# Edge attention, its feed-forward and the second experts layer: one program in ten node blocks in place of three stages

## What was changed

The stages `stage_feed_forward` and `stage_experts1` go. `stage_attention` does their work in ten blocks of 256 nodes, each in ten segments, and a segment of each live block is put behind every attention slot on every engine; a block starts when the groups that hold its nodes have been stored. Slots 0 to 85 are attention slots. Block b has its first segment behind slot 18 + 8b, so block 9 has its ten segments after the last attention slot. The group's one-hots and the softmax masks are made in the stage before, stored in DRAM and loaded; `x` and `u`, which have the biases added, go through DRAM too. In the attention stage, keys are added and multiplied in place in the gathered ring, queries have one PSUM buffer in place of two, the sums have one in place of two, and the scaling of the scores moves from VectorE to ScalarE.

```diff
-RING1 = 8
-LAG = SGG + 2
+LAG = SGG + 3
+SLOTS = NG + LAG
-INS = 3
+INS = 2
+RINGC = 9
+BC = 2
+CB = BC * P
+NC = NP // CB
...
 # stage_sums_experts, VectorE
+                def spots(i):
+                    dve.wait_ge(db_got[i % 2], 16 * (i // 2 + 1))
...
+                    nc.vector.tensor_scalar(ohT[:, i % 2, :], db[:, i % 2, :], g.qnode[:, 0:1], None, ALU.is_equal).then_inc(s.ohT_ready, 1)
...
                 def group(i):
                     if i + 2 < NG and i >= 1:
                         windows_of(i + 2)
+                    spots(i)
...
+                def add_biases(b):
...
+                    nc.vector.tensor_tensor(xb, xb, g.bb[:, :].unsqueeze(1).to_broadcast([P, BT, D]), ALU.add)
+                    nc.vector.tensor_tensor(ub, ub, g.ab[:, :].unsqueeze(1).to_broadcast([P, BT, D]), ALU.add).then_inc(s.biased, 1)
...
 # stage_sums_experts, SyncE
+                            if 1 <= b < NG - 2:
+                                keep_windows(b + 2)
+                            keep_spots(b)
+                            if b + 2 < NG:
+                                load_nodes(b + 2)
+                            for n in pair(b - 1):
+                                keep_masks(n)
...
+SEGMENTS = (
+    (("att", 0),),
+    (("wo", 0),),
+    (("turnN", 0), ("f", 0), ("f", 1), ("y", 0), ("f", 2), ("y", 1)),
+    (("f", 3), ("y", 2), ("f", 4), ("y", 3), ("f", 5), ("y", 4)),
+    (("f", 6), ("y", 5), ("f", 7), ("y", 6), ("y", 7), ("norm", 0)),
+    (("turnX", 0), ("A", 0), ("logits", 0), ("A", 1)),
+    (("mix", 0), ("A", 2), ("C", 0), ("A", 3)),
+    (("C", 1), ("A", 4), ("C", 2)),
+    (("A", 5), ("C", 3), ("A", 6), ("C", 4)),
+    (("A", 7), ("C", 5), ("C", 6), ("C", 7), ("out", 0)))
+
+def order1(slots):
+    start = [(NG // NC + 1) * (b + 1) + LAG + 2 if slots else 8 * b + 1 for b in range(NC)]
+    out = []
+    for i in range(start[-1] + 1 + len(SEGMENTS)):
+        for b in range(NC):
+            if i == start[b] - 1:
+                out.append(("load", b, min(max(i - LAG, 0), NG)))
+        if i < slots:
+            out += [("slotA", i, 0), ("slotB", i, 0)]
+        for b in range(NC):
+            if 0 <= i - 1 - start[b] < len(SEGMENTS):
+                out += [(what, b, e) for what, e in SEGMENTS[i - 1 - start[b]]]
+    return out
...
-def stage_attention(nc, d, g):
+def stage_attention(nc, d, g, redo):
...
-        psQ = m.ps("psQ", [P, 2, TP, D])
+        psQ = m.ps("psQ", [P, TP, D])
-        psG = m.ps("psG", [P, 2, 512])
+        psG = m.ps("psG", [P, 512])
+        psR = m.ps("psR", [P, 3, 512])
...
-                    nc.vector.scalar_tensor_tensor(out=heads(i), in0=heads(i), scalar=DH ** -0.5,
+                    for t in range(TP):
+                        sc = S[:, i // SGG % 2, i % SGG * TP + t, :]
+                        ins = nc.scalar.activation(sc, sc, ACT.Identity, scale=g.ews[:, i * TP + t:i * TP + t + 1])
...
 # stage_attention, VectorE: slot(i) with add, multiply, reduce, weigh and the softmax steps, then
+                    for what, b, e in order:
+                        if what == "slotA":
+                            slot(b)
+                        if what == "att":
+                            attention(b)
+                        if what == "wo":
+                            after_attention(b)
+                        if what == "norm":
+                            finish(b)
+                        if what == "logits":
+                            gates(b)
+                        if what == "mix":
+                            mix(b)
+                        if what == "C":
+                            sum_expert(b, e)
...
 # stage_attention, TensorE
                 def queries(i):
-                    pe.wait_ge(ohT_ready, i + 1)
-                    if i >= 2:
-                        pe.wait_ge(product, i - 1)
+                    pe.wait_ge(in_got[i % INS], 48 * (i // INS + 1))
+                    if i >= 1:
+                        pe.wait_ge(s.product, i)
...
 # stage_attention, SyncE
+                        if what == "load":
+                            if not redo:
+                                sp.wait_ge(s.stored, 16 * e)
+                            load_block(b)
+                            if not redo:
+                                sp.wait_ge(blk_got[b % 2], 48 * (b // 2 + 1))
...
-def stage_feed_forward(nc, d, g):
...
-def stage_experts1(nc, d, g):
...
+        g.mw1, g.mw2 = (m.sb(f"mw{j}", [P, E1, DK, D]) for j in range(2))
+        stage_attention(nc, d, g, False)
         with ExitStack() as scores:
...
-        stage_feed_forward(nc, d, g)
-        stage_experts1(nc, d, g)
+        stage_attention(nc, d, g, True)
```

More of the change, by code:

```diff
@@ L895, in stage_all_windows0, with gates_dve @@
         nc.all_engine_barrier()
[L898 removed]
+def gates_dve(nc, dve, g, r, t, i, n, psL, bias, last, bt=BT):
     def red(out, op):
@@ L1420, in program @@
                     if not redo:
+                        pe.wait_ge(s.boB_ready, 1)
+                        for k in range(DK):
+                            ins = nc.tensor.matmul(psM[:, k * P:(k + 1) * P], boB[:, k, :], g.ident[:, :], start=True, stop=True)
+                        ins.then_inc(s.bo_made, 1)
                         pe.wait_ge(s.qrow_ready, 1)
@@ new lines, in stage_attention @@
+        psF, psL = psT[0:1, 0:P], psT[0:1, P:2 * P]
+        psCol, psCarry = psT[:, P:P + 2], psT[0:1, P + 4:P + 4 + H * VW]
+        order = order1(0 if redo else SLOTS)
+        assert redo or all(e > DONE_AFTER[b] for what, b, e in order if what == "load")
+        bank, before, last, turn_of = {}, {}, {}, 0
+        for what, b, e in order:
+            for unit in {"att": ("turnA",), "wo": ("wo",), "turnN": ("turnN",), "f": ("f",), "turnX": ("turnX",), "A": ("A",),
+                         "logits": ("logits",), "mix": ("gateT", "bias"), "C": ("C",), "y": ("y",) if e == 0 else ()}.get(what, ()):
+                if unit == "y":
+                    n = 2
+                elif unit == "f":
+                    n = e % 2
+                else:
+                    n, turn_of = turn_of, (turn_of + 1) % 3
+                bank[unit, b, e] = n
+                before[unit, b, e] = last.get(n)
+                last[n] = (unit, b, e)
@@ L1579, in tiles, with softmax, guarded @@
             return range(i * TP, min((i + 1) * TP, TE))
+        def softmax(i, step):
+            n = i // SGG - 1
+            return n if i % SGG == step and 0 <= n < NSG else None
+        def guarded(eng, program):
+            if redo:
+                with eng.If(eng.value_load(g.over[0:1, 0:1], min_val=0, max_val=2 * NP)):
+                    program(eng)
+            else:
+                program(eng)
         with nc.Block() as block:
@@ L1716, in _ @@
-                nc.vector.memset(eft[ED:ED + 1, :, :], 1.0)
-                nc.vector.memset(ends[:, :, :], -FAR)
-                nc.vector.memset(fs[:, :], -FAR)
-                nc.vector.memset(S[:, :, :, :], 0.0).then_inc(filled, 1)
-                spots(0)
-                spots(1)
-                dve.wait_ge(filled, 1)
-                for i in range(SLOTS):
-                    s = i // SGG - 1
-                    now = i % SGG == 0 and 0 <= s < NSG
-                    after = i % SGG == 1 and 0 <= s < NSG
+                    n = i // SGG
@@ L1727, in _, with slot @@
+                def slot(i):
                     j = i - LAG
-                    if j > 0 and j % SGG == 0:
+                    if 0 < j < NG and j % SGG == 0:
                         carry(j)
-                    if i + 2 < NG:
-                        spots(i + 2)
+                    if (n := softmax(i, 1)) is not None:
+                        rows(n)
+                        factor(n)
                     if i < NG:
                         add(i)
-                    if now:
-                        scan(s)
@@ L1736, in _ @@
-                    if after:
-                        subtract(s)
+                    if (n := softmax(i, 0)) is not None:
+                        scan(n)
+                    if (n := softmax(i, 2)) is not None:
+                        subtract(n)
                     if i < NG:
                         multiply(i)
-                    if now:
-                        scan_back(s)
+                    if (n := softmax(i, 0)) is not None:
+                        scan_back(n)
+                    if (n := softmax(i, 1)) is not None:
+                        columns(n)
+                        maximum(n, 0)
@@ L1742, in _ @@
                     if i < NG:
                         reduce(i)
-                    if now:
-                        rows(s)
-                    if 0 <= j + 1 < NG:
-                        windows_of(j + 1)
-                    if now:
-                        factor(s)
-                    if i < NG:
-                        scale(i)
-                    if now:
-                        columns(s)
```

(162 more changed lines are left out.)

1067 lines of the change are left out of this document (463 added, 604 removed).

## The computation

```
x = x + gnn0(layernorm(x), src, dst, edge_type)           # 2500 nodes x 256, 40000 edges sorted by dst
x = x + ffn0(layernorm(x))                                # 6 experts, top 2
x = x + gnn1(layernorm(x), edge_attr, edge_weight, ...)   # edge attention and feed-forward
x = x + ffn1(layernorm(x))                                # 8 experts, top 2

# gnn1
xn = layernorm(x) * ln1_g + ln1_b
q, k, v = xn @ Wq + bq, xn @ Wk + bk, xn @ Wv + bv        # 8 heads of 32
ep = edge_attr @ We + be
scores = einsum('ehd,ehd->eh', q[dst], k[src] + ep[:, None]) * scale * edge_weight
m = segment_max(scores, dst); ex = exp(scores - m[dst])
out = segment_sum(ex / segment_sum(ex, dst)[dst] * v[src], dst) @ Wo + bo
x = x + alpha * out
x = x + beta * (gelu(layernorm2(x) @ W1 + b1) @ W2 + b2)  # W1 256 x 1024

# ffn1
for e in range(8):
    out = out + combine[:, e] * (gelu(tokens @ w1[e] + b1[e]) @ w2[e] + b2[e])   # out starts as tokens
```

## Baseline

| | |
|---|---|
| median of 3 runs | 2139.91 us (2137.94 to 2145.9) |
| the profiled execution's own time | 2149.34 us |
| its span in the profile | 2147.3 us |
| TensorE matmul (PE) busy | 1800.7 us (84%) |
| VectorE (DVE) busy | 960.6 us (45%) |
| ScalarE (ACT) busy | 422.3 us (20%) |
| GpSimd (POOL) busy | 677.5 us (32%) |

### Profiler output for the unedited kernel

The page is one execution under the profiler, slowest core; times in us unless marked ns, Lnnn a source line. Parts: engine busy times, 40 slices in busy tenths (PEclk is TensorE's granted clock), DMA queues, the critical chain, the costliest instruction groups (busy, mean ns, idle before and its releaser), DMA issues. The chain is left out here.

```text
span 2147.3 us, 20717 instructions
## 1 busy us (share of the span) xinstructions
PE 1800.7 (84%) x6297; PEld 971.7 (45%) x6297; DVE 960.6 (45%) x2194; ACT 422.3 (20%) x808; POOL 677.5 (32%) x655
## 2 busy tenths in 40 slices
PE   4899376989999999961588888888874998999998
PEld 2454122434545445540444444444423665566665
DVE  5522142112232323341788898888842232234433
ACT  2111001213132232310111111111111232323321
POOL 0000564464454540005266566666602000000000
PEclk9999567999999999985567686867766999899999
DMA  6233732232232421017466776767603000000000
GB/s 220 98 137 130 241 99 81 71 102 71 72 119 67 122 66 48 1 54 231 115 190 195 198 208 192 211 192 207 195 8 120 11 0 1 0 10 10 10 10 10
DMA packets 119487, 221.23 MB, mean 103 GB/s; under 512 B 18495, under 2 KB 78671, under 8 KB 116815
## 3 DMA queue, kind: packets, MB, share of 16 engines
q0 software_dynamic: 40192, 123.51, 19.9%
q1 hardware_dynamic: 79183, 96.40, 14.3%
HBM read 171.99 MB, written 47.85 MB: 102 GB/s over the span
## 5 line engine op out<-in xcount | busy, mean ns | idle before, releaser
L1588 POOL DMA_INDIRECT att_kv<-table_kv,g_srcI x314 | 345.7, 1101 | 408.0 <-POOLq L1521 178.5
L1095 POOL DMA_INDIRECT ex_hg<-table_h,z_idx x314 | 303.9, 968 | 268.8 <-PE ex_psG L1357 169.6
L1822 PE MATMUL att_psG<-att_pv,att_oh 128*42 128x264 f32 x628 | 245.9, 533 | 42.0 <-issue 32.8
L1357 PE MATMUL ex_psG<-ex_hg,ex_oh 128*42 128x256 f32 x628 | 189.2, 429 | 54.6 <-DVE ex_oh L1103 37.1
L1822 PEld LDWEIGHTS att_psG<-att_pv,att_oh 128*42 128x42 f32 x628 | 81.5, 153 | 177.9 <-issue 165.2
L736 PE MATMUL tab_psH<-g_u,tab_xT 128*128 128x512 f32 x320 | 146.0, 609 | 8.6 <-DVE g_u L540 8.6
L2653 PE MATMUL ex_psA<-ex_xT,g_mw 128*128 128x512 f32 x320 | 151.7, 619 | 1.1 <-ACT ex_xT L2605 1.1
L1357 PEld LDWEIGHTS ex_psG<-ex_hg,ex_oh 128*42 128x42 f32 x628 | 67.0, 128 | 175.9 <-issue 105.5
L2673 PE MATMUL ex_psC<-g_mw,ex_h 128*128 128x256 f32 x640 | 143.7, 379 | 0.0
L2673 PEld LDWEIGHTS ex_psC<-g_mw,ex_h 128*128 128x128 f32 x640 | 121.3, 190 | 29.3 <-issue 13.8
L2590 DVE SCALAR_TENSOR_TENSOR ex_acc<-ex_psC,ex_gate,ex_acc 128x256 f32<-128x256 f32 x160 | 69.2, 478 | 119.0 <-PE ex_psC L2673 118.0
(11 more groups left out here) (301 smaller groups left out, 2193.3 us busy)
## 6 DMA issues: line engine op xcount, KB each, us to landing
table_h<-tab_hs SPq DMA_DIRECT2D x20, 1024.0 KB
att_eft<-in_eft SPq DMA_DIRECT2D x79, 128.0 KB
att_db<-table_dst SPq DMA_DIRECT2D x79, 126.0 KB
table_kv<-ex_qkv SPq DMA_DIRECT2D x5, 1024.0 KB
ex_hg<-table_h,z_idx POOLq DMA_INDIRECT x314
att_kv<-table_kv,g_srcI POOLq DMA_INDIRECT x314
att_qw<-table_q SPq DMA_DIRECT2D x79, 63.0 KB
e_experts<-in_w SPq DMA_DIRECT2D x18, 256.0 KB
```

What stands on the lines that cost most here:

```text
L1095: nc.gpsimd.indirect_dma_start(hg[:, t % RING0, :], None, d.h[:, :], bass.IndirectOffsetOnAxis(ap=g.idx0[:, t:t + 1], axis=0)).then_inc(go ...
L1357: ins = nc.tensor.matmul(psG[0:WG, 0:D], oh[:, i % 3, t % TP, :], hg[:, t % RING0, :], start=(t % TP == 0), stop=last)
L1588: nc.gpsimd.indirect_dma_start(kv[:, t % (RING1 * TP), :], None, d.kv[:, :], bass.IndirectOffsetOnAxis(ap=g.srcI[:, t:t + 1], axis=0)).the ...
L1822: ins = nc.tensor.matmul(out[0:WG, :], oh[:, i % 2, t % TP, :], pv[:, i % 2, t % TP, :, :].rearrange("p a c -> p (a c)"), start=(t % TP == ...
```

## Expected

TensorE was taken to bound the mixed slots. 975 us until the stage, 30 to fill, 126 for 18 slots without blocks, 830 for 68 mixed slots and 105 for remaining blocks gave 2066 us; predicted 2065, between 1965 and 2140.

## Measured

The edit cost 5.7% of the run time.

The changed kernel takes 2266.58 us (median of 10 runs, 2261.72 to 2273.09) against 2143.08 us before (10 runs): 1.0573 times the time, 95% interval 1.0546 to 1.0601. It is slower, and outside the range that was forecast. The experiments ran on two chips, each beside the kernel before; their ratios are to the fast executions of it there, since some fell in a slower state. The profiled execution's span is 2260.9 us, against 2147.3 us.

The account below looks back on a forecast made before the run.

Parts of the forecast that it names:

- 9.9 us of TensorE work at full clock: Mixed slot: attention 4.1 us a group plus feed-forward and experts 5.8 us a slot, against about 7.0 + 6.6 us before.
- near 7.7 us a slot: VectorE in a mixed slot: loses about 0.9 us and gains 2.3 us or more, so it stays below TensorE.
- I allow 2.3 us of stalls, 12.2 us a slot: Mixed slots: stalls added to 9.9 us of TensorE work; 68 slots at 12.2 us make 830 us.
- TensorE should become the limit and keep its clock: Mixed slots: TensorE at 9.9 us outweighs VectorE near 7.7 us, its clock held as at 0.99 in the earlier mixed stage.
- no overlap and a lower clock: Mixed slots, the slower case: VectorE's in-order waits on TensorE and back give 13.8 us a slot, 2175 us; slower had 0.11.
- 105 us for the blocks left after the last slot: End of the attention stage: blocks remaining after the last slot, whose chains nothing covers, take 105 us.
- halving the blocks costs TensorE little: Experts' matmul chain: 3.45 us for 16 of 256 columns, 3.43 us for 8 of 512, so almost no cost.
- The fill: Start of the attention stage: 30 us to fill, then 18 slots without blocks at 7 us, 126 us.

## Afterwards

### Why the prediction was wrong

The main cause: in the mixed stretch a piece of a block follows each attention slot, and VectorE, which takes its instructions in program order, did the block's norms, gates and sums before the steps of the next slot that TensorE needs. TensorE stood idle for them, with one query buffer to fill, and ran at the lower clock behind the longer waits. With only the next slot's add, multiply and carry (the small product with which every fourth group's sums begin) moved ahead of the block's pieces on VectorE, the same work took 2148.53 us in place of 2266.58, a ratio to the kernel before of 1.0012 (0.9983 to 1.0042) in place of 1.0573. Moving those three steps took back 118 of the 123.5 us that were lost; add and multiply alone gave about half (2205.22 us).

- *The work was sized nearly right.* The forecast put 9.9 us of TensorE work at full clock into a mixed slot. Eight slots and the block that goes with them, a period, had TensorE busy for 98.3 us at a granted clock of 0.85, which is 10.4 a slot. VectorE was put near 7.7 us a slot (the terms given, 468 / 79 - 0.9 + 2.3, make 7.3) and was 63.3 us in eight, 7.9.
- *The step that failed* is the price of a mixed slot: "I allow 2.3 us of stalls, 12.2 us a slot", with "TensorE should become the limit and keep its clock" behind it. A period took 116.0 us, 14.5 a slot. TensorE's idle time was 17.7 us, 2.2 a slot, as much as was allowed; but it was busy 12.3 us a slot for the 10.4 us of work, so the clock cost 1.9 us a slot more, which the sum had at nothing. The forecast named VectorE's in-order waits and the query buffer, and gave "no overlap and a lower clock" 13.8 us a slot as its way to the other side. That is what came: the whole mixed stretch took 938 us, 13.8 for each of its 68 slots.
- *What the waits were.* The forecast did not follow VectorE's order through one period. There the gates and the norms behind the output projection and the feed-forward each stand between TensorE's last matmul of a segment and what it needs next, and TensorE stood for 2.9 to 4.2 us behind each of the three. With the three steps moved, a period had 8.9 us of idle time and a clock of 0.93, and a slot took 99.1 / 8 = 12.4 us: the forecast's figure is that of a better order, with 1.1 us idle and 0.8 us of lost clock in it.
- *"Keep its clock"*, as in the earlier mixed stage at 0.99, failed with the waits. The first eight matmuls of 256 columns behind each of the three took 3.6 to 3.8 us, in place of 1.73. That the clock is a part of its own was shown by dummy matmuls put into the waits: with some 7.5 us more work a period, the period fell from 116.0 to 112.6 us with the clock at 0.92, and the kernel took 2237.8 us. The Trainium skill, in "TensorE: Matmul & The Clock Gate", section "What's actually happening", says that the default is the throttled state and that activity releases it. The trace agrees: 0.85 in periods with 17.7 us of idle time, 0.92 with the dummy matmuls in part of it, and 0.93 where only 8.9 us were idle.
- *"105 us for the blocks left after the last slot"* was 149 us. A block of 256 nodes alone takes 71 to 72 us, where half of a 512-node block had taken 52.7 (a tenth of the 195 and 332 us of the old stages). TensorE's work in it is 49 us at full clock, 46 before, so that halving the blocks costs TensorE little held for the work; the rest is its turns, norms and gates, which nothing covers there. The forecast said so, and sized it too small. With all blocks put behind the slots, where each stands nearly alone, the kernel took 2393.7 us (one run).
- *The fill* (30 us, and 18 slots without blocks at 7 us, ending at 1131 us) ended at 1173. The 30 us were right, with the first add at 1008.1 us where the sum has 1005; the slots took 165 us in place of 126. Loading the weights later gave nothing, 2266.5 us; a third buffer for the group's inputs, as the kernel before had, gave 18 us of span. The rest of these 42 us is not settled.

The three terms account for the miss: the stretch from the first block to the last group's store took 938 us in place of 830, the fill 42 us more, the end 44 us more, together 194 us over a forecast of 2066. Set against the kernel before they also say why even the better order is only level with it. As an estimate from the rates above and the kernel before's 7.08 us a group, the mixed stretch's work one after the other (60 groups at 7.08 us, 50 us in which the old stage drained, 8.4 blocks at 52.7) had taken 918 us before, so mixing in the order of the changed kernel saved nothing; the fill's 19 groups took 31 us more than at 7.08, and the end 65 us more than 1.6 blocks at 52.7. The better order brings the mixed stretch to 817 us, about 100 under the old 918, and the fill, 7 us longer still, and the end take that back.

What stays open: no run gave the queries a second buffer with the order left as it was, so how much of the loss that alone would have taken back is not shown. With all slots ahead of all blocks the single buffer cost little (7.4 us a slot, 7.1 before). The smaller parts of the change, as the scaling moved to ScalarE, had no run of their own.

The stored one-hots and masks, another part of the change, cost little, as forecast: the attention stage's first add started 4.7 us later.

### What to carry to other kernels

When two programs are merged slot by slot, follow the order on the engine that is *not* the bottleneck through one period: whatever the next slot of the bottleneck needs goes ahead of the other program's chains, above all where a single buffer lies between the two engines. A wait on TensorE is to be priced with the slow matmuls behind it, here about as dear as the wait itself: 14.7 us of lost clock beside 17.7 us of idle time in 116.0 us. The Trainium skill, "Perfetto Trace Analysis", section "Optimization Strategy", says that regimes with different limits may gain by interleaving. Here, against eight slots and a block one after the other in the new form (131 us, from one run), the gain was 15 us a period with the order as it was and 32 with three steps moved. What the smaller blocks, the longer fill and the uncovered end cost came off it, and against the kernel before nothing was left.

### What the runs showed of the hardware

A kernel with more TensorE work can be faster: 440 matmul instructions on the identity put into TensorE's waits, with results that nobody reads, took 29.5 us off the span (2260.9 to 2231.4), 25 of them in the mixed stretch where they run (938 to 913). The granted clock rose from 0.85 to 0.92 in a period. It did not rise everywhere: behind one of the long waits the same eight matmuls fell from 3.63 to 1.96 us, behind another they stayed at 3.71.

The fill's DMA traffic, 207 to 210 GB/s in three kernels, one of them with the weights loaded later, looked like a ceiling and was not: with three input buffers it was 228 GB/s, and in the first part of the changed kernel's own fill, from 1008 to 1045 us, with the weights coming in, it was 375 GB/s.
